# Attention in a layernorm, attention and mixture-of-experts kernel: exponentials turned by VectorE in 32x32 blocks, values laid out block-diagonal with a column of ones

### What does this kernel compute?

```python
xn = _layernorm(x)
qkv = (xn @ qkv_w.T).reshape(Bb, Nn, 3, H, hd).transpose(2, 0, 3, 1, 4)
q, k, v = (qkv[0], qkv[1], qkv[2])
attn = jnp.einsum('bhnd,bhmd->bhnm', q, k) * scale
attn = jnp.where(m != 0.0, attn * m, -jnp.inf)      # m: band of width 16, weights (8 - d/2)/8
attn = jax.nn.softmax(attn, axis=-1)
s = (jnp.einsum('bhnm,bhmd->bhnd', attn, v)).transpose(0, 2, 1, 3).reshape(Bb, Nn, C) @ proj_w.T + proj_b
# g: silu of (one of 8 experts by argmax, scaled, plus a shared expert) of xn
x = x + s * g
```

### Which lines change?

The exponentials are turned by two transposes of VectorE a step, each of 128x512 in blocks of 32x32, in place of eight TensorE transposes and ScalarE's copy. What was 64 key places of one group becomes two halves of 32, k = 0 and 1, which are accumulated in PSUM. As VectorE turns only within each block, the four head slots stay on their own 32 partitions; the values are therefore laid block-diagonal over the slots, 32 columns and a column of ones for each, and a product has 132 columns. The column of ones gives the sums of the exponentials, whose reciprocal is then taken from PSUM. The turned work lags one step instead of two behind the scores, the product two instead of three. The columns of the value projection are permuted on the host and the rows of the output projection no longer are, and the values go to DRAM with padding between sequences. The bank order of the scores changes with the masks. PSUM freed by the transposes gives a fourth bank to the other matmuls.

```diff
@@ sizes
+VQ = C // HS
+VW = VC + 1
...
-MB = 3
+MB = 4
...
-LAST = U + 3
+LAST = U + 2
...
-        PTs = [sb(f"PTs{i}", [P, G, P]) for i in range(2)]
+        PTs = [sb(f"PTs{i}", [P, 2, KC, 2, P]) for i in range(2)]
...
-        VB = [sb(f"VB{i}", [P, 2, C]) for i in range(2)]
+        VB = [sb(f"VB{i}", [P, 2, 2, HS, 2 * VW]) for i in range(2)]
...
-        psT = ctx.enter_context(nc.psum_tensor("psT", [P, 2, 512], F32))
-        psV = ctx.enter_context(nc.psum_tensor("psV", [P, 512], F32))
+        psV = ctx.enter_context(nc.psum_tensor("psV", [P, KC, 512], F32))
...
+                at = first_key(n)
+                for h in range(HS):
+                    sp.dma_start(VB[n % 2][QB * h:QB * h + QB, :, :, h, 1:1 + VQ].rearrange("p i k c -> p (i k) c"),
+                                 v_dram[at:at + P, h * VQ:(h + 1) * VQ].rearrange("(a p) c -> p a c", p=QB)).then_inc(x_v[n % 2], 16)
...
-            def pt_out(n):
-                act.wait_ge(a_T, n + 1)
-                if n >= 2:
-                    act.wait_ge(a_PV, n - 1)
-                copy(PTs[n % 2][:, :, :], psT[:, :, :].rearrange("p b (g c) -> p (b g) c", c=P)).then_inc(a_PT, 1)
...
-            def total(n):
+            def flipped(n):
                 dve.wait_ge(a_exp, n + 1)
-                reduce(sm[:, :], Sx[n % 3][:, :, 0:KW], AX, ALU.add).then_inc(a_sum, 1)
-                dve.wait_ge(a_sum, n + 1)
-                nc.vector.reciprocal(rs[n % 2][:, :, :, :], sm[:, :].rearrange("p (j r i) -> p j i r", j=KC, r=HS)).then_inc(a_rec, 1)
+                if n >= 2:
+                    dve.wait_ge(a_PV, n - 1)
+                for k in range(2):
+                    last = nc.vector.transpose(PTs[n % 2][:, k, :, :, :].rearrange("p j i (r q) -> p (j i r) q", q=QB),
+                                               Sx[n % 3][:, :, k * QB:(k + 1) * QB])
+                last.then_inc(a_PT, 1)
 
             def divide(n):
                 dve.wait_ge(a_PV, n + 1)
+                for j in range(KC):
+                    sums = psV[:, j, j:j + 2 * HS * VW].rearrange("p (i c) -> p i c", c=VW)[:, :, VC * j]
+                    ins = nc.vector.reciprocal(rs[n % 2][:, j, :, :].rearrange("p i s -> p (i s)"), sums)
+                ins.then_inc(a_rec, 1)
                 dve.wait_ge(a_rec, n + 1)
                 if n >= 1:
                     dve.wait_ge(a_OT, n)
-                v = psV[:, :].rearrange("p (j k c) -> p j k c", j=KC, c=VC)
...
+                v = psV[:, :, 1:1 + 2 * HS * VW].rearrange("p j (i c) -> p j i c", c=VW)
+                inverse = rs[n % 2][:, :, :, :].rearrange("p j i s -> p j (i s)")
+                o = O[:, :, :, :, :].rearrange("p j i s d -> p j (i s) d")
...
+            for v in VB:
+                for h in range(HS):
+                    for c in (0, 2 * VW - 1):
+                        ins = nc.vector.memset(v[QB * h:QB * h + QB, :, :, h, c:c + 1], 1.0)
+            ins.then_inc(s_one, 1)
...
-                for i in range(2):
-                    block = block_of(n, i)
-                    k = block % (HALF // QB)
-                    mm(psS[:, i, 0:BW], identb[:, :], maskb[:, mask_kind(block), :, :].rearrange("p g k -> p (g k)"),
+                kind = 2 * mask_kind(n)
+                for j in range(KC):
+                    mm(psS[:, j, 0:BW], identb[:, :], maskb[:, kind:kind + 2, :, :].rearrange("p i r k -> p (i r k)"),
                        start=True, stop=False)
-                    for j in range(KC):
-                        last = mm(psS[:, i, j * HS * KW:(j + 1) * HS * KW], qBD[h % 2][:, j, k, :, :].rearrange("p s q -> p (s q)"),
-                                  kBD[h % 2][:, j, :, k * QB:k * QB + KW], start=False, stop=j == KC - 1)
+                    for i in range(2):
+                        k = block_of(n, i) % (HALF // QB)
+                        last = mm(psS[:, j, i * HS * KW:(i + 1) * HS * KW], qBD[h % 2][:, j, k, :, :].rearrange("p s q -> p (s q)"),
+                                  kBD[h % 2][:, j, :, k * QB:k * QB + KW], start=False, stop=i == 1)
...
-            def turn(n):
-                pe.wait_ge(a_exp, n + 1)
-                if n >= 1:
-                    pe.wait_ge(a_PT, n)
-                for g in range(G):
-                    last = flip(psT[:, g // 4, g % 4 * P:(g % 4 + 1) * P],
-                                Sx[n % 3][:, 2 * g:2 * g + 2, :].rearrange("p i k -> p (i k)"), ident)
-                last.then_inc(a_T, 1)
...
                pe.wait_ge(a_PT, n + 1)
-                pe.wait_ge(x_v[n % 2], 32 * (n // 2 + 1))
+                pe.wait_ge(x_v[n % 2], 16 * HS * (n // 2 + 1))
+                if n == 0:
+                    pe.wait_ge(s_one, 1)
                 if n >= 1:
                     pe.wait_ge(a_nrm, n)
-                for g in range(G):
-                    rows = psV[:, :].rearrange("p (j i r c) -> p j i r c", j=KC, i=2, c=VC)
-                    last = mm(rows[:, g // HS, :, g % HS, :], PTs[n % 2][:, g, :], VB[n % 2][:, :, g * VC:(g + 1) * VC], start=True, stop=True)
+                for j in range(KC):
+                    for i in range(2):
+                        at = j + i * HS * VW
+                        for k in range(2):
+                            last = mm(psV[:, j, at:at + HS * VW], PTs[n % 2][:, k, j, i, :],
+                                      VB[n % 2][:, i, k, :, VW * j:VW * j + VW], start=k == 0, stop=k == 1)
```

More of the change, by code:

```diff
@@ L69 @@
 C_MASK = C_TILE + NT
-C_END = C_MASK + 3 * KW
+C_END = C_MASK + 6 * KW
 def constants(bias):
@@ L87, in constants @@
     key = np.arange(KW)[None, :]
-    kinds = (band, band & (key >= WIN), band & (key < QB + WIN))
+    kinds = (band & (key >= WIN), band, band, band, band, band & (key < QB + WIN))
     c[:, C_MASK:] = np.concatenate([np.where(k, 0.0, NEG) for k in kinds], 1)
@@ L94, in block_of, with mask_kind, first_key @@
     return n // 2 * 4 + n % 2 + 2 * i
[L97 to L102, removed]
-    block = block_of(n, i)
-    first, lo = block // (SEQ // QB) * SEQ, block * QB - WIN
-    a, b = max(lo, first), min(lo + KW, first + SEQ)
-    return a, b, i * KP + a - lo
+def mask_kind(n):
+    return 0 if n % UB == 0 else 2 if n % UB == UB - 1 else 1
+def first_key(n):
+    return n // UB * PADW + block_of(n, 0) % (SEQ // QB) * QB
 def pair_at(n, lag):
@@ L136, in jobs_of @@
         found += [("v", t) for t in range(n * BT, n * BT + BT)]
-    if n >= 5 and n % 2 == 1 and (n - 5) // 2 < T:
-        found.append(("pr", (n - 5) // 2))
+    if n >= 4 and n % 2 == 0 and (n - 4) // 2 < T:
+        found.append(("pr", (n - 4) // 2))
     return found
@@ L146, in result_at @@
 def result_at(n):
-    return [c for c in range(NC) if max(C_STEP + 2 + c, 4 * c + 7) == n]
+    return [c for c in range(NC) if max(C_STEP + 2 + c, 4 * c + 6) == n]
 ORDER = [job for n in range(-1, LAST + 1) for job in jobs_of(n)]
@@ L176, in build @@
         mx = [sb(f"mx{i}", [P, 2 * G]) for i in range(3)]
-        sm = sb("sm", [P, 2 * G])
         rs = [sb(f"rs{i}", [P, KC, 2, HS]) for i in range(2)]
@@ L198, in build @@
         identb = sb("identb", [P, P], BF16)
-        maskb = sb("maskb", [P, 3, G, KW], BF16)
+        maskb = sb("maskb", [P, 6, HS, KW], BF16)
         slot = sb("slot", [P, T], U32)
@@ L222, in build @@
         ones = rcst[:, C_ONE - C_STAY:C_ONE - C_STAY + P]
-        maskf = rcst[:, C_MASK - C_STAY:].rearrange("p (m k) -> p m k", m=3)
+        maskf = rcst[:, C_MASK - C_STAY:].rearrange("p (m k) -> p m k", m=6)
         psS = ctx.enter_context(nc.psum_tensor("psS", [P, 2, 512], F32))
-        psT = ctx.enter_context(nc.psum_tensor("psT", [P, 2, 512], F32))
-        psV = ctx.enter_context(nc.psum_tensor("psV", [P, 512], F32))
+        psV = ctx.enter_context(nc.psum_tensor("psV", [P, KC, 512], F32))
         psM = [ctx.enter_context(nc.psum_tensor(f"psM{i}", [P, 512], F32)) for i in range(MB)]
@@ L235, in build @@
         s_x = [sem(f"s_x{i}") for i in range(len(GROUPS))]
-        s_const, s_wq, s_ws, s_wr, s_fill, s_zero, s_cast = (
-            sem("s_" + n) for n in ("const", "wq", "ws", "wr", "fill", "zero", "cast"))
+        s_const, s_wq, s_ws, s_wr, s_fill, s_zero, s_cast, s_one, s_pad = (
+            sem("s_" + n) for n in ("const", "wq", "ws", "wr", "fill", "zero", "cast", "one", "pad"))
         s_dve, s_bn, s_var, s_sqrt = (sem("s_" + n) for n in ("dve", "bn", "var", "sqrt"))
@@ L243, in build @@
         m_full = [sem(f"m_full{i}") for i in range(MB)]
-        a_qk, a_S, a_mul, a_max, a_sub, a_exp, a_T, a_PT, a_V, a_PV, a_sum, a_rec, a_nrm, a_OT, a_s = (
-            sem("a_" + n) for n in ("qk", "S", "mul", "max", "sub", "exp", "T", "PT", "V", "PV", "sum", "rec", "nrm", "OT", "s"))
+        a_qk, a_S, a_mul, a_max, a_sub, a_exp, a_PT, a_V, a_PV, a_rec, a_nrm, a_OT, a_s = (
+            sem("a_" + n) for n in ("qk", "S", "mul", "max", "sub", "exp", "PT", "V", "PV", "rec", "nrm", "OT", "s"))
         x_v, x_vd = ([sem(f"x_{n}{i}") for i in range(2)] for n in ("v", "vd"))
@@ L303, in _ @@
```

(64 more changed lines are left out.)

### What does the profiler show before the change?

How to read it: one execution, slowest core, us unless ns; L and a number is a source line. 1 busy time by engine, 2 the same in 40 slices (tenths; PEclk the granted TensorE clock), 3 DMA queues, 4 the chain that set the end, 5 groups by cost and what they waited for, 6 DMA issues and landing times.

```text
span 658.2 us, 11350 instructions
## 1 busy us (share of the span) xinstructions
PE 607.4 (92%) x3870; PEld 528.6 (80%) x3870; DVE 440.1 (67%) x901; ACT 302.2 (46%) x570; POOL 185.8 (28%) x160
## 2 busy tenths in 40 slices
PE   1689899999999999999999999999999798979994
PEld 1467789868888898889899888899889776877893
DVE  6646646895667455465445456446689999998885
ACT  1455454647563543442443443443546263635440
POOL 5001001147851010011001001101645555542230
PEclk9979999999899999999999999999999899999997
DMA  8323342112236456457456466452313333321101
GB/s 291 104 98 138 103 161 75 43 43 93 102 103 198 136 164 214 146 158 203 139 173 193 150 173 169 144 168 65 112 58 108 104 112 104 105 91 42 33 18 40
DMA packets 76424, 80.24 MB, mean 122 GB/s; under 512 B 5704, under 2 KB 73936, under 8 KB 76368
## 3 DMA queue, kind: packets, MB, share of 16 engines
q1 hardware_dynamic: 67680, 66.02, 32.3%
q0 software_dynamic: 3072, 8.39, 3.9%
q10 hardware_dynamic: 5616, 5.11, 2.3%
HBM read 56.70 MB, written 22.81 MB: 121 GB/s over the span
## 4 chain that ended last, share of the span: by engine, by line
PE 62%; DVE 17%; issue 8%; POOL 6%; ACT 5%; DMA 1%; another core or an unknown queue 0%; DVEq 0%; POOLq 0%; ACTq 0%
PE psM L969 11%; PE psV L920 11%; PE psS L890 8%; PE psM L946 5%; PE psT L899 4%; PE psM L910 4%; PE psM L978 4%; PE psM L867 3%; PE psM L927 3%; PE psM L941 3%; DVE O L745 3%; POOL EB L431 3%; ACT qBD L481 3%; ACT kBD L462 2%; DVE Sx L705 2%
## 5 line engine op out<-in xcount | busy, mean ns | idle before, releaser
L419 POOL TENSOR_TENSOR Sx<-Sx,mx 128x752 f32<-128x752 f32 x64 | 93.7, 1465 | 431.8 <-DVE mx L712 431.7
L920 PE MATMUL psV<-VB,PTs 128*128 128x64 f32 x1024 | 122.1, 273 | 7.2 <-DVE O L745 7.1
L920 PEld LDWEIGHTS psV<-VB,PTs 128*128 128x128 f32 x1024 | 119.4, 192 | 9.2 <-issue 7.3
L890 PE MATMUL psS<-kBD,qBD 128*128 128x188 f32 x512 | 104.2, 327 | 0.0
L890 PEld LDWEIGHTS psS<-kBD,qBD 128*128 128x128 f32 x512 | 87.5, 194 | 11.1 <-issue 2.9
L705 DVE TENSOR_TENSOR Sx<-psS,cst 128x752 f32<-128x752 f32 x64 | 60.1, 940 | 45.0 <-PE psS L890 42.6
L745 DVE TENSOR_TENSOR O<-psV,rs 32x128 f32<-32x128 f32 x256 | 71.5, 279 | 24.4 <-PE psV L920 19.9
L969 PE MATMUL psM<-xT,EB 128*128 128x128 f32 x624 | 77.6, 278 | 1.6 <-ACT kBD L462 1.6
L462 ACT ACTIVATE PTs<-psT 128x1024 f32<-128x1024 f32 x64 | 65.3, 1020 | 29.7 <-PE psT L899 24.7
L969 PEld LDWEIGHTS psM<-xT,EB 128*128 128x128 f32 x624 | 73.9, 192 | 4.3 <-ACT kBD L462 3.6
L492 ACT ACTIVATE Sx<-Sx 128x752 f32<-128x752 f32 x64 | 53.0, 828 | 44.0 <-POOL Sx L419 44.0
(11 more groups left out here) (108 smaller groups left out, 772.0 us busy)
## 6 DMA issues: line engine op xcount, KB each, us to landing
EB<-in_L_ffn_gate_w SPq DMA_DIRECT2D x39, 256.0 KB, 2.8
EB<-in_L_ffn_up_w SPq DMA_DIRECT2D x39, 256.0 KB, 3.1
EB<-in_L_ffn_down_w SPq DMA_DIRECT2D x39, 256.0 KB, 3.3
VB<-v_dram SPq DMA_DIRECT2D x112, 47.0 KB
stage<-xs_dram SPq DMA_DIRECT2D x39, 128.0 KB, 6.3
ys_dram<-yb ACTq DMA_DIRECT2D x39, 128.0 KB, 3.0
xs_dram<-blank SPq DMA_DIRECT2D x9, 512.0 KB, 4.9
v_dram<-vS SPq DMA_DIRECT2D x8, 512.0 KB, 3.8
```

Of the source, the lines that this page charges most:

```text
L419: nc.gpsimd.tensor_tensor(s, s, mx[n % 3][:, :].unsqueeze(2).broadcast_to([P, 2 * G, KW]), ALU.subtract).then_inc(a_sub, 1)
L890: last = mm(psS[:, i, j * HS * KW:(j + 1) * HS * KW], qBD[h % 2][:, j, k, :, :].rearrange("p s q -> p (s q)"), kBD[h % 2][:, j, :, k * QB: ...
L920: last = mm(rows[:, g // HS, :, g % HS, :], PTs[n % 2][:, g, :], VB[n % 2][:, :, g * VC:(g + 1) * VC], start=True, stop=True)
```

### How fast was the old version?

| what | value |
|---|---|
| time, median of 3 | 661.13 us (658.65 to 662.3) |
| profiled execution, its own time | 660.08 us |
| span in the profile | 658.2 us |
| mean granted TensorE clock | 0.981 |
| TensorE busy | 607.4 us (92%) |
| TensorE weight loads busy | 528.6 us (80%) |
| VectorE busy | 440.1 us (67%) |
| ScalarE busy | 302.2 us (46%) |
| GpSimd busy | 185.8 us (28%) |
| chain of waits | TensorE 62%, VectorE 17%, issue 8%, GpSimd 6%, ScalarE 5%, DMA 1% |

### Faster or slower?

Change in run time: -3.3%.

The changed kernel takes 638.5 us (median of 4, 637.8 to 642.4), the kernel before 661.6 us on the same chip: a ratio of 0.967, 95% interval 0.962 to 0.972, so 23 us faster. The profiled spans are 637.4 and 658.2 us.

The account below looks back on a forecast made before the run. The prediction took TensorE to bound most of the span and VectorE the stretch from about 500 to 600 us. 661 - 40 + 10 - 2 gave 629, put at 633 us, 8 times in 10 between 614 and 654.

Parts of the forecast that it names:

- 45 steps follow TensorE and shorten by 0.9 us each: Steps bounded by TensorE: some 45 lose 0.9 us each as its transposes go, 40 us in all.
- 4 us had been taken back for the routing steps: Total raised from the summed 629 us to 633 us, since the routing steps give back less.
- The DMA share should bear the smaller pieces; one step less of lag takes 2 us off the end: Value loads in 256-byte pieces fit the DMA share of 0.54; the shorter lag saves about 2 us at the end.
- the way to a slower kernel: Transposes at 1.24 us each, plus values or turned blocks late at TensorE: near 675 us; chance of slower 0.10.
- VectorE gains 0.7 us a step: VectorE's work each step: transposes and reciprocals add 1.42 + 0.48 us, sums and old reciprocal save 0.93 + 0.25 us.
- the fear of 1.24 us: VectorE's 512-column transposes might cost 311 ns for every 128 columns, 1.24 us each, 1.8 us more a step.
- Fourteen steps follow VectorE and lengthen by 0.7 us: Steps bounded by VectorE: fourteen grow by 0.7 us each, 10 us in all.
- The wider product costs near 130 ns: TensorE's 1,024 matmuls with the values, 132 columns for 64: near 130 ns each, 10 us more in all.

### Why was the prediction right in its total and wrong in its parts?

The time was forecast at 633 us, between 614 and 654 us, and measured at 638.5 us. The direction and the place were right; that the sum came out so near is in part luck, since errors in it offset each other.

**The cause.** TensorE bounds the steps with the experts, 19 to 37 of the 64, and these give 20.6 of the 20.8 us between the two profiled executions. The change takes eight TensorE transposes a step away, and it turns one of the two PSUM banks that they wrote into a fourth bank for the other matmuls. Both are needed. With eight constant transposes put back on the four banks the kernel takes 665.8 us for 638.5 us: all of the gain is gone. With three banks and no transposes it takes 656.1 us: 17.5 of 23 us are gone. With both put back, steps 19 to 37 take 234.1 us, against 233.3 us before and 212.7 us in the changed kernel, so the two account for the whole gain there. The section "Specifications (TRN2)" of the page "PSUM — Partial Sum Buffer" in the Trainium skill gives eight banks per partition; the banks of the two kernels, 2 + 2 + 1 + 3 before and 2 + 2 + 4 after, add up to that, so the fourth was to be had only by freeing one.

**"45 steps follow TensorE and shorten by 0.9 us each."** This step failed. It took TensorE's busy time for its limit and left the fourth bank, which the diff shows, out of the sum. The busy time did fall by 0.93 us a step in steps 19 to 37, but only with the fourth bank did the steps follow it. With three banks they shorten by 0.52 us each (233.3 to 223.8 us, the shorter lag included), since TensorE then waits for banks: it is idle 6.4 of 195 us. The fourth bank takes another 0.62 us off each, so 1.14 us in all. The number of steps was off the other way: all steps up to 42 together gave 27.2 us for the 40 us forecast, from which only 4 us had been taken back for the routing steps. The missing part lies in the first 19 steps, which gave 2.9 us where 0.9 us a step would be 17 us. Steps 8 to 12 take 32.5 us before and 32.6 us after; TensorE was busy 31.2 us of them and VectorE 29.0 us, and it is 28.5 us and 30.9 us now. With one of VectorE's transposes left out they take 30.3 us, so VectorE bounds them now. And step 18 lost 6.5 us.

**"The DMA share should bear the smaller pieces; one step less of lag takes 2 us off the end."** The end gave 2.6 us. But the average share said nothing of one late transfer; late values stood in the prediction only as a part of the way to a slower kernel. With the product a step earlier, the values, asked for behind the scattered rows in SyncE's order, held TensorE for 6 us at step 18. With the values asked for first in each step, step 18 takes 6.2 us for 12.9 us and the kernel 633.1 us.

**"VectorE gains 0.7 us a step."** The mechanism held and the size was off. A transpose takes 0.685 us, forecast at 0.71 us, and two in a row 1.29 us, since they overlap a little. A reciprocal takes 0.17 us, forecast at 0.24 us, and a pair 0.26 us, which was the larger error. Over the whole span the transposes are busy 82.8 us and the new reciprocals 16.4 us, the sums and the old reciprocals were busy 59.2 and 16.2 us: 23.8 us more, 0.37 us a step. The section "The three transpose paths" of the page "VectorE: DVE Perf Modes" in the Trainium skill has 311 ns for a 128x128 VectorE transpose of bfloat16, in 32x32 blocks only. The trace has 312 ns for float32, and four times the columns cost 2.2 times as much, so the fear of 1.24 us was unfounded.

**"Fourteen steps follow VectorE and lengthen by 0.7 us."** Steps 42 to 53 lengthened by 0.52 us each, 5.7 us, and steps 53 to 63 by 1.6 us: 7.3 us for the 10 us forecast. That VectorE bounds the first of them is shown: with one of its transposes left out they shorten by 0.67 us each. That they lengthened by 0.52 us and not by 0.37 us goes with VectorE's busy time there, which grew from 87.1 to 93.7 us, 0.60 us a step. The new work less the old is 3.9 us of these 6.6 us. The final products and sums, which are slow wherever a product of GpSimd overlaps them, take 1.6 us more in all. The overlap fell on other instructions than before: the product of silu rose from 825 to 1,397 ns on average, and the product behind it fell from 1,387 to 1,154 ns. No run isolated this.

**"The wider product costs near 130 ns."** 139.0 us over 1,024 matmuls is 136 ns each. The mean holds the stretches at a lower clock; from 200 to 450 us, at full clock, it is 46.1 us over 368, 125 ns. So the forecast was 5 ns too high there and 6 ns too low over the whole span.

### What carries over to other kernels?

When an operation leaves the busiest engine, ask what it held as well as what it took: here the kernel was 17.5 us slower with the bank alone taken away and 27.3 us slower with the transposes alone put back. That is more than the 23 us gained when added up, since each gain needs the other: with less work a step TensorE stays busy only if it also has the bank. Count for each stretch which engine ends the wait, and put the cost of the new work only where the engine that takes it over sets the pace. When a consumer moves a step nearer, look at the order in which its loads are issued and at how many buffers lie between: two buffers of turned blocks fitted the shorter lag, and with the longer one the same two cost VectorE 81 us of waiting in 220 us and the kernel 14 us (649.1 us, and 635.1 us with a third buffer).

### What did the runs show of the hardware?

A VectorE transpose of float32 costs 312 ns for 128 columns and 685 ns for 512: by these two, as an estimate, 0.97 ns for each further column above a fixed part of some 190 ns.

A matmul of 64 columns and one of 132 columns cost nearly the same, 118 and 125 ns between 200 and 450 us, where the weight load of each takes 117 and 120 ns (35.5 us over 304 and 44.2 us over 368): the width was almost free.

A stall of 6 us of TensorE was followed by a product at little over half speed, 3.86 us for 2.08 us, with a granted clock of 0.50 from 192.4 to 196.4 us, which is the lower level of 1.2 GHz. The stall thus cost more than its own length.

A VectorE instruction of 128x512 takes about three times as long when a tensor instruction of GpSimd runs inside it. Late in the changed kernel (start us, us, engine, line, operation):

```profile
485.78 0.65 DVE L782 SCALAR_TENSOR_TENSOR xnT<-EB,xnT 128x512 f32<-128x512 f32 x1
511.73 2.10 DVE L782 SCALAR_TENSOR_TENSOR xnT<-EB,xnT 128x512 f32<-128x512 f32 x1
511.99 1.28 POOL L444 TENSOR_TENSOR xnT<-EB,xnT 128x512 f32<-128x512 f32 x1
```

The final products and sums take 0.65 to 0.72 us wherever no GpSimd product overlaps, and 1.34 to 2.31 us in the 14 places where one does.
